# One scatter of the bins, carried through all stages from the lookups to the first norm

**Trace summary.** One profiled execution on the slowest core, in us unless ns is written; L12 is line 12 of the kernel. 1 busy time (PEld: TensorE's weight loads), 2 busy tenths in 40 slices (PEclk: granted clock), 3 DMA queues, 4 the chain that ended last, 5 costly groups with the idle time before them and its releaser, 6 DMA issues. The chain is left out here.

```text
span 6861.0 us, 87557 instructions
## 1 busy us (share of the span) xinstructions
PE 5084.8 (74%) x21976; PEld 3349.2 (49%) x21977; DVE 2850.6 (42%) x6134; ACT 1150.4 (17%) x2799; POOL 2280.6 (33%) x2415
## 2 busy tenths in 40 slices
PE   5519169996939887677577777486979797979857
PEld 3415057446924576443355433254968343434433
DVE  4456189204250132556587466677141202020142
ACT  2312046001300122111101111001222101010020
POOL 2771610461527123277522377521014000000014
PEclk9999999996969978888889888898979898989955
DMA  0000023434634245499854599764036432414234
GB/s 15 2 1 1 20 93 144 142 129 130 211 132 154 74 140 185 137 306 307 246 179 142 173 306 307 211 208 126 0 122 194 143 136 80 149 54 161 68 81 120
DMA packets 477265, 949.51 MB, mean 138 GB/s; under 512 B 111984, under 2 KB 285403, under 8 KB 474653
## 3 DMA queue, kind: packets, MB, share of 16 engines
q1 hardware_dynamic: 325308, 638.92, 27.5%
q0 software_dynamic: 114208, 281.05, 13.6%
q10 hardware_dynamic: 37568, 27.34, 1.4%
HBM read 732.28 MB, written 214.82 MB: 138 GB/s over the span
## 5 line engine op out<-in xcount | busy, mean ns | idle before, releaser
L1150 PE MATMUL banks<-ring,xn 128*128 128x512 f32 (+1 forms) x3500 | 1358.9, 550 | 145.4 <-DMA ring<-adjacency 145.4
L1150 PEld LDWEIGHTS banks<-ring,xn 128*128 128x128 f32 x3500 | 629.1, 192 | 863.3 <-issue 715.9
L992 POOL DMA_INDIRECT rows<-pairs,idxr x832 | 806.7, 970 | 239.2 <-issue 216.5
L1877 PE MATMUL banks<-agg,hotT 128*128 x1664 | 634.7, 487 | 231.2 <-issue 222.3
L1731 POOL IOTA found_i<- 128x25 int32 x4 | 0.6, 148 | 1809.0 <-ACTq L1727 1389.0
L377 POOL DMA_INDIRECT bin_table<-bins_pay,bins_row x392 | 456.5, 1164 | 428.9 <-DVE nodes_row L767 153.4
L377 POOL DMA_INDIRECT dst_table<-nodes_pay,nodes_row x392 | 378.8, 966 | 643.1 <-DVEq L1118 474.3
L1877 PEld LDWEIGHTS banks<-agg,hotT 128*128 128x128 f32 x1664 | 306.3, 225 | 509.2 <-issue 500.6
L2130 PE MATMUL banks<-msg,hot 128*128 128x264 f32 x1664 | 426.0, 402 | 54.5 <-DVE msg L2100 37.3
L1850 DVE TENSOR_TENSOR prod<-banks,rows 128x512 f32<-128x512 f32 x416 | 267.7, 685 | 420.5 <-DMA rows<-pairs,idxr 279.4
L1603 PE MATMUL banks<-xT,w1r 128*128 128x128 f32 (+1 forms) x3088 | 417.2, 289 | 0.3 <-DMA w1r<-in_L_ffn_W 0.3
(11 more groups left out here) (350 smaller groups left out, 6804.1 us busy)
## 6 DMA issues: line engine op xcount, KB each, us to landing
ring<-adjacency SPq DMA_DIRECT2D x150, 1280.0 KB
spill<-rows SPq DMA_DIRECT2D x208, 512.0 KB
rows<-spill SPq DMA_DIRECT2D x208, 512.0 KB
w1r<-in_L_ffn_W SPq DMA_DIRECT2D x114, 512.0 KB
adjacency<-strips SPq DMA_DIRECT2D x13, 3200.0 KB
w1r<-in_L_ffn_w SPq DMA_DIRECT2D x65, 512.0 KB
rows<-home_rows SPq DMA_DIRECT2D x35, 640.0 KB
ring<-adjacency SPq DMA_DIRECT2D x25, 640.0 KB
```

The lines of the kernel that those rows point to most:

```text
L992: nc.gpsimd.indirect_dma_start(rows[:, row, :], None, table, bass.IndirectOffsetOnAxis(ap=idxr[:, at + g:at + g + 1], axis=0))\
L1150: last = nc.tensor.matmul(K.ps[2 * (g % 2) + o][:, 0:wd], x[:, t * D + o * P:t * D + (o + 1) * P], ring[:, n % R, 0:wd // cols, q * SPAN_S ...
L1877: last = nc.tensor.matmul(K.ps[2 + 2 * (jj % 2) + g // 2][:, g % 2 * D:(g % 2 + 1) * D], hotT[:, jj % 2, g * P:(g + 1) * P], tile_of(q, t) ...
```

**Starting point.**

| | before |
|---|---|
| median of 3 runs | 6865.72 us |
| profiled execution, its own time | 6862.74 us |
| its span in the trace | 6861.0 us |
| TensorE busy | 5084.8 us (74%) |
| VectorE busy | 2850.6 us (42%) |
| GpSimd busy | 2280.6 us (33%) |
| mean granted TensorE clock | 0.881 of full speed |

**Task.**

```python
x = x + gnn0(layernorm(x), src, dst, edge_weight)    # segment_sum(w * x[src], dst) @ W, relu
x = x + moe0(layernorm(x))
x = x + gnn1(layernorm(x), src, dst, edge_weight)    # x @ W_self + segment_sum(...) @ W_neigh + b
x = x + moe1(layernorm(x))
x = x + attention(layernorm(x), src, dst)            # 2 layers, softmax over each node's edges
x = x + moe2(layernorm(x))
x = x + gnn3(layernorm(x), src, dst, edge_weight)    # 3 layers with batch norm
x = x + moe3(layernorm(x))
```

**Patch.** One `Scatter` object keeps its place and its counts over all stages. Only its last share waits for what is in flight. The shares become 104, 24, 30, 156, 12, 6 and 11 (the last in `load_nodes`), and the norm sends the other 49. `ready` is waited for only in part 2 of the bins. The nodes' scatter is written the same way, its shares as before.

```diff
 class Scatter:
-    def __init__(self, nc, st, table, row, pay, first, cols):
...
-    def whole(self, pool, ready=None, per=1):
+        self.next, self.sent = 0, [0] * 4
+
+    def columns(self, pool, count, ready=None, per=1):
         W = self.words
-        sent = [0] * 4
-        for n in range(self.n):
-            c = self.first + n
+        for n in range(count):
+            c = self.next
+            self.next += 1
             if ready is not None and (n == 0 or c % per == 0):
                 pool.wait_ge(ready, c // per + 1)
-            h = n // 8 % 4
-            if n % 8 == 0 and sent[h]:
-                pool.wait_ge(self.landed[h], 16 * sent[h])
-            sent[h] += 1
+            h = c // 8 % 4
+            if c % 8 == 0 and self.sent[h]:
+                pool.wait_ge(self.landed[h], 16 * self.sent[h])
+            self.sent[h] += 1
             self.nc.gpsimd.indirect_dma_start(self.table, bass.IndirectOffsetOnAxis(ap=self.row[:, c:c + 1], axis=0),
                                               self.pay[:, c * W:(c + 1) * W], None).then_inc(self.landed[h], 16)
+
+    def finish(self, pool):
+        self.columns(pool, COLS - self.next)
         for h in range(4):
-            if sent[h]:
-                pool.wait_ge(self.landed[h], 16 * sent[h])
+            pool.wait_ge(self.landed[h], 16 * self.sent[h])
...
-SHARES = (140, 48, 32, 130, 10, 6)
+SHARES = (104, 24, 30, 156, 12, 6, 11)
+READY = COLS // 7
...
+    def beside_bins(part, pool, ready):
+        if part == 2:
+            scatter.columns(pool, SHARES[0], ready, READY)
+
+    def beside_nodes(part, pool, ready):
+        scatter.columns(pool, SHARES[1 + part])
...
-        load_nodes(nc, K, A["x"])
-        first = sum(SHARES)
-        layer_norm(nc, K, K.x, K.xn, beside=lambda st2: Scatter(nc, st2, K.bin_table, bins.row, bins.pay, first, COLS - first))
+        load_nodes(nc, K, A["x"], lambda pool: of_bins.columns(pool, SHARES[6]))
+        layer_norm(nc, K, K.x, K.xn, beside=of_bins.finish)
         build_adjacency(nc, K)
```

More of the change, by code:

```diff
@@ L220, in _, with load_nodes @@
                 nc.vector.tensor_copy(K.ident_bf[:, :], K.ident[:, :]).then_inc(ready, 1)
-def load_nodes(nc, K, x):
+def load_nodes(nc, K, x, beside):
     with stage(nc) as st:
@@ L227, in load_nodes, with _ @@
         with nc.Block() as block:
+            @block.gpsimd
+            def _(pool):
+                beside(pool)
             @block.vector
@@ L359, with __init__ @@
 class Scatter:
-    def __init__(self, nc, st, table, row, pay, first, cols):
-        self.nc, self.table, self.row, self.pay = nc, table, row, pay
-        self.first, self.n, self.words = first, cols, table.shape[1]
+    def __init__(self, nc, st, table, row, pay):
+        self.nc, self.table, self.row, self.pay, self.words = nc, table, row, pay, table.shape[1]
         self.landed = [st.sem(f"landed{h}") for h in range(4)]
-    def whole(self, pool, ready=None, per=1):
+        self.next, self.sent = 0, [0] * 4
+    def columns(self, pool, count, ready=None, per=1):
         W = self.words
-        sent = [0] * 4
-        for n in range(self.n):
-            c = self.first + n
+        for n in range(count):
+            c = self.next
+            self.next += 1
             if ready is not None and (n == 0 or c % per == 0):
                 pool.wait_ge(ready, c // per + 1)
-            h = n // 8 % 4
-            if n % 8 == 0 and sent[h]:
-                pool.wait_ge(self.landed[h], 16 * sent[h])
-            sent[h] += 1
+            h = c // 8 % 4
+            if c % 8 == 0 and self.sent[h]:
+                pool.wait_ge(self.landed[h], 16 * self.sent[h])
+            self.sent[h] += 1
             self.nc.gpsimd.indirect_dma_start(self.table, bass.IndirectOffsetOnAxis(ap=self.row[:, c:c + 1], axis=0),
                                               self.pay[:, c * W:(c + 1) * W], None).then_inc(self.landed[h], 16)
+    def finish(self, pool):
+        self.columns(pool, COLS - self.next)
         for h in range(4):
-            if sent[h]:
-                pool.wait_ge(self.landed[h], 16 * sent[h])
+            pool.wait_ge(self.landed[h], 16 * self.sent[h])
 def items_of_slots(nc, K, lane, chunk, item, home, idx):
@@ L546, in rank @@
             made, counted, kept = (st1.sem(x) for x in ("made", "counted", "kept"))
-            scatter1 = beside(0, st1)
             with nc.Block() as block:
@@ L551, in _ @@
                 def _(pool):
-                    if scatter1:
-                        scatter1.whole(pool)
+                    beside(0, pool, None)
                 @block.vector
@@ L597, in rank @@
                 st2.sem(x) for x in ("chain", "rows", "totalled", "begun", "cut", "evened", "steps_done"))
-            scatter2 = beside(1, st2)
             with nc.Block() as block:
@@ L602, in _ @@
                 def _(pool):
-                    if scatter2:
-                        scatter2.whole(pool)
+                    beside(1, pool, None)
                 @block.tensor
@@ L664, in rank @@
                                      "ready"))
-            scatter3 = beside(2, st3)
             half = UB * P
@@ L672, in _ @@
                 def _(pool):
-                    if scatter3:
-                        scatter3.whole(pool, ready, COLS // PARTS_OUT)
+                    beside(2, pool, ready)
                 @block.tensor
@@ L779, in number_pieces @@
         compared, summed, chain, ended, moved = (st.sem(x) for x in ("compared", "summed", "chain", "ended", "moved"))
-        scatter = beside(st)
         with nc.Block() as block:
@@ L784, in _ @@
             def _(pool):
-                scatter.whole(pool)
+                beside(pool)
             @block.sync
@@ L948, in _, with place_edges @@
                 sp.wait_ge(back, 32 if chunks else 16)
-def place_edges(nc, K, src, dst, weight, bins, nodes):
-    def share(n):
-        return lambda st: Scatter(nc, st, K.bin_table, bins.row, bins.pay, sum(SHARES[:n]), SHARES[n])
+def place_edges(nc, K, src, dst, weight, bins, nodes, scatter):
+    def beside_bins(part, pool, ready):
[3 more added lines that the diff above has]
+        scatter.columns(pool, SHARES[1 + part])
     with stage(nc) as st:
@@ L962, in place_edges @@
         pieces, chunks = PieceStarts(st, PAIRS), NodeStarts(st, HIGH)
[L963 to L968, removed]
+        rank(nc, K, digits, of_bin.low, of_bin.high, PAIRS, pieces, bins.row[:, :], PIECES, beside_bins)
+        rank(nc, K, digits, of_node.low, of_node.high, HIGH, chunks, nodes.row[:, :], CHUNKS, beside_nodes)
+        number_pieces(nc, K, pieces.ends, lambda pool: scatter.columns(pool, SHARES[4]))
+        number_chunks(nc, K, chunks.ends, lambda pool: scatter.columns(pool, SHARES[5]))
 def gather_rows(nc, pool, edges, table, rows, idxr, gathered, staged, passed, used, spilled, per):
@@ L1112, in spmm @@
         used, summed, kept = (st.sem(x) for x in ("used", "summed", "kept"))
-        scatter = beside(st) if beside else None
         def width(g):
@@ L1121, in _ @@
             def _(pool):
-                if scatter:
-                    scatter.whole(pool)
+                if beside:
+                    beside(pool)
             @block.sync
@@ L2478, in build @@
         bins, nodes = Rows(st, "bins"), Rows(st, "nodes")
-        place_edges(nc, K, A["src"], A["dst"], A["edge_weight"], bins, nodes)
+        of_bins, of_nodes = Scatter(nc, st, K.bin_table, bins.row, bins.pay), Scatter(nc, st, K.dst_table, nodes.row, nodes.pay)
+        place_edges(nc, K, A["src"], A["dst"], A["edge_weight"], bins, nodes, of_bins)
         K.x, K.xn, K.agg = (st.sb(n, [P, NT * D]) for n in ("x", "xn", "agg"))
-        load_nodes(nc, K, A["x"])
-        first = sum(SHARES)
-        layer_norm(nc, K, K.x, K.xn, beside=lambda st2: Scatter(nc, st2, K.bin_table, bins.row, bins.pay, first, COLS - first))
+        load_nodes(nc, K, A["x"], lambda pool: of_bins.columns(pool, SHARES[6]))
+        layer_norm(nc, K, K.x, K.xn, beside=of_bins.finish)
         build_adjacency(nc, K)
[L2485 to L2488, removed]
+        beside = [lambda pool: of_nodes.columns(pool, COLS // 2), lambda pool: of_nodes.columns(pool, COLS - COLS // 2 - 16),
+                  of_nodes.finish]
         layers = [
```

**Effect.** The edit saved 2.3% of the run time.

The kernel takes 6710.12 us (median of 4 runs, 6705.67 to 6715.59) against 6866.93 us for the kernel before beside it. The ratio is 0.9773, with a 95% interval of 0.9761 to 0.9786.

What follows compares the result with a forecast made beforehand. Up to the adjacency matrix, stages each as long as their slowest engine, with GpSimd issuing all 392 bin columns first. Savings of 48 + 32.5 + 4.5 + 109 - 29 = 165 us gave 6701 us, range 6683 to 6725 us.

Steps and rivals of the forecast that it cites:

- the main cause: Lookups of the nodes: without GpSimd's 153.4 us wait for the nodes' rows, 156 columns fit under 207 us, minus 109 us.
- the small stages: Numbering and the load of the nodes, ahead of the adjacency matrix: claimed to come out about even.
- the end of the bins' lookups: Lookups of the bins: GpSimd ends with the other engines, minus 46 us for 36 columns and 2 us for the landing.
- a landing no longer waited for: Stage ends: minus 2 us each in the bins' lookups and nodes' one-hots; in the count scan, within its minus 4.5 us.
- The count scan: Stage ahead of the adjacency matrix: 2 columns and a landing less, minus 4.5 us.
- The dropped columns of the one-hots: One-hots of the nodes: 48 columns become 24, those dropped are quick ones at the end, minus 30.5 us and 2 us.
- Numbering, load and norm: Numbering and load of the nodes about even; the first norm issues 49 columns instead of 26, plus 29 us.
- The way to a slower kernel: TensorE's long products: less rest, lower clock; 3% or more lost on 5085 busy us, about 6880 us; slower: 0.02.

**Why the prediction was right, and where its sum was off.**

The prediction was 6701 us, from 6683 to 6725, and faster with a chance of 0.97. Measured were 6710.12 us, 156.8 us less than before where 165 were forecast. The range held and the main cause was named; the sum was 8 us too large because the ends of the stages and the small stages were priced wrong, most of all the end of the bins' lookups. "Column" below is one indirect DMA of 128 edges, a "lookup" the part of `rank` that finds each edge's row.

- **The main cause is the needless wait of GpSimd for the nodes' rows.** In the nodes' lookups GpSimd sends columns of the bins, whose rows were finished a stage earlier, yet it waited for parts of the nodes' rows, 153.4 us in all, and its columns then ran on 111 us after the other engines had ended. The prediction said that without it 156 columns fit under the lookups and 109 us go; that stage fell from 318.2 to 205.9 us, by 112.3. (It read one column in 491 to 620 us; that is the end of one begun at 490.12, and none was begun in that stretch.) Some 2 us of it are not the tail: the other engines ended 205.2 us after the start of the stage instead of 207.5, and what made them faster was not tested. Dropping this wait alone, with the old shares and all landing waits in place, took the kernel from 6863.07 to 6754.27 us, 108.8 of the 156.8 us. With the new shares but this wait and the landing waits both kept, the kernel took 6829.73 us, and the stage stayed at 317.9 us.
- **The new shares are the second part.** The prediction took 36 columns at 1.27 us from the bins' lookups and 24 from the nodes' one-hots, and put 23 into the norm for 29 us. On top of the dropped wait, the new shares moved the start of the adjacency from 787.28 to 748.96 us, by 38.3 us (landing waits in place in both kernels); with the wait kept they moved it by 38.6 us. So each part gives its gain without the other. With the wait kept that is in part luck: the stage of the nodes' lookups kept its length only because the last wait, now for an earlier part of the rows, ended 28.7 us earlier in the stage and made room for 20 more columns behind it.
- **The term that was off most: the end of the bins' lookups.** The prediction took 48 us from this stage, 46 for the columns and 2 for a landing no longer waited for. The stage shrank by 42.5 us. The columns went as forecast: GpSimd's last ends at 253.77 us instead of 299.29. But the next stage began 9.3 us after it, where before it had begun 6.0 us after the last column with its landing. With 96 columns instead of 104 the stage change took 0.73 us after VectorE's last work, so those 9 us belong to GpSimd behind its last column. They were 3 us more than before where 2 us less had been forecast.
- **The landing waits are the smallest part.** The prediction took off 2 us for a landing no longer waited for at each of three stages. From GpSimd's last column to the next stage it had been 6.0, 6.0 and 4.7 us in the bins' lookups, the one-hots and the count scan, and became 9.3, 3.0 and 3.1. The waits alone do not make this: put back into the kernel after, they gave 10.6, 4.4 and 4.5 us, and moved the start of the adjacency by 6.3 us over all stages. A landing wait is about 1 us at a stage end, as most of the time of a stage change is there with or without it. The count scan, with 2 columns less, gave 2.7 us where 4.5 were forecast; without any edit to it that stage was seen to differ by 1.6 us. The Trainium skill says why a column's row ends before its data is there, in "Perfetto Trace Analysis", section "DMA Instruction — SWDGE (GPSIMD)": the profile's end is that of descriptor generation. The trace agrees: a quick column took 0.97 us, and the median from issue to landing is 2.1 us.

```profile
bin_table<-bins_pay,bins_row POOLq DMA_INDIRECT x392, 2.1
```

- **The dropped columns of the one-hots were the quick ones.** The prediction took 1.27 us for each of the 24, though others in that stage take 2.7 to 4.1 us, and had 32.5 us; the stage lost 33.6 us. The slow ones stand beside VectorE's one-hot operations (3.89 and 3.07 us), the quick ones behind them, and a shorter share drops those behind. The rest of the 33.6 us is the stage end, 3.0 us shorter where 2 had been forecast. The Trainium skill states a lock in "SBUF — State Buffer", section "SBUF: two separate sides": one pair of ports is held for a whole instruction, by an operation of VectorE with two inputs from SBUF or by one of GpSimd that reads SBUF. The trace agrees with columns of 4.12 and 2.68 us beside those operations and of 20.74 us beside a scan of 20.57 us, each ending 0.8 to 0.9 us after the operation; that the ports are the cause was not tested.

```profile
263.02 3.89 DVE L564 TENSOR_TENSOR lo<-iota,node_low 128x3584 bf16<-128x3584 f32 x1 [9.43 <-PEq L130]
263.63 4.12 POOL L381 DMA_INDIRECT bin_table<-bins_pay,bins_row  x1 [9.87 <-SPq L553]
266.83 3.07 DVE L564 TENSOR_TENSOR hi<-iota,node_high 128x2800 bf16<-128x2800 f32 x1
268.06 2.68 POOL L381 DMA_INDIRECT bin_table<-bins_pay,bins_row  x1 [0.30 <-issue]
...
327.13 20.57 DVE L620 TENSOR_TENSOR_SCAN S<-places 128x9800 f32<-128x9800 bf16 x1 [16.52 <-PEq L130]
327.75 20.74 POOL L381 DMA_INDIRECT bin_table<-bins_pay,bins_row  x1 [3.58 <-ACTq L602]
```

- **Numbering, load and norm.** They were taken as even, even and +29 us, and came to +1.5, +2.8 and +31.0 us. In the norm the 23 columns cost the 29 us, and from GpSimd's last column to the adjacency it is 12.0 us instead of 10.2. In the load of the nodes GpSimd's 11 columns now end last, at 665.7 us, and the norm starts 2.3 us later: the load was no free place for 11 columns.
- **The way to a slower kernel did not come.** Less rest for TensorE ahead of its long products could have lowered its clock. From the start of the adjacency on, the kernel takes 5964 us against 5963 before, at a granted clock of 0.86 in both. The prediction's price for it was not consistent either: 3% of 5085 us is 153 us, and 6880 us would take a loss of 3.5%.

**What to carry to other kernels.**

When work is spread over stages as filler, look at what each piece waits for: a wait that belongs to the stage's own output can hold work that does not need it, and it shows as an idle filler engine first and as a tail of that engine alone later. Read from the trace how long the stage change takes behind the filler engine's last piece (here 2 to 9 us): a share that ends level with the other engines still delays the stage by that much. Taking pieces out of it pays only where they are cheaper elsewhere: with eight columns moved to the norm the lookups ended 9 us sooner, but the norm took 10.7 us more and the adjacency began 1.5 us later. Price a column by the rows at the end of its stage, since those are the ones that a smaller share drops.

**What was not expected of the hardware.**

- GpSimd's stage change takes very different times, and what sets it stays open. The times are from the end of its last column to the first work of the next stage. Without a landing wait the next stage began 9.3 us after the last of 104 columns in the bins' lookups, but 3.0 us after it in the one-hots and 3.1 us in the count scan. With the landing waits back it was 10.6 us in the bins' lookups, and in the kernel before, with 140 columns and its landing waits, 6.0 us. A late landing does not explain the 9.3 us: the packets of the last column are over by 257 us, and from 257 to 263 us no DMA queue moved a packet. No run here tells what GpSimd does in that time.
- The nodes' lookups do not feel TensorE's clock. In the run with the new shares and both kinds of waits kept, the granted clock was 0.50 in the nodes' lookups, the lower of its two levels (1.2 and 2.4 GHz), and the other engines ended 207.5 us after the start of the stage; before, at 1.00, it was 207.5 us too. Of two kernels without the wait for the nodes' rows, the one with landing waits had a clock of 0.50 there and the kernel after 1.00, and both took 205.2 us:

```profile
420.00:627.00 207.00, 192.79 (x1395) 117.06 (x1417) 129.98 (x224) 58.36 (x98) 72.74 (x75) 0.50 0.01 2
```

```profile
496.00:703.00 207.00, 201.81 (x1421) 117.26 (x1419) 129.63 (x223) 58.33 (x98) 44.80 (x47) 1.00 0.01 1
```

The first is the run with both kinds of waits kept, the second the kernel before (busy time by stretch). TensorE is marked busy for most of the stage in both, and yet half the clock cost nothing; its two largest groups of matmuls took 261 and 224 ns on average in both. A high busy share did not show here that the clock sets the length of the stage; what does was not tested.
